# Heads of both quads in one strip of 32 rows ahead of the output projection of layers 2 and 3

## The diff under test

Of the mix products of quad 1 (in the three cases above, not for the last image) the stationary operand now begins 16 columns earlier in `v_pad`, so that its values land in rows 16 to 31 of the strip and its denominator in row 0. GpSimd multiplies each quad with a column of zeros and ones (`of_quad`) and adds the two, in four multiplications and two additions of 128 x 512, once the inverses are ready. `pick_b` has 24 rows and spreads the inverses of both quads in one product, so there are two spreads, two copies and two scalings in place of four, and they begin four steps later. The output product of a half is one, with `w_both`, whose rows are those of both quads' weights. The setup gains 17 small DMAs on SyncE's queue and five small VectorE operations.

```diff
-FINISHED = ["inv0", "inv1", "inv2", "inv3", "out0", "out1"]
+FINISHED = ["inv0", "inv1", "out0", "out1"]
...
-        inv_rows = [qp["h"][0:12, :], kp["h"][0:12, :]]
+        inv_rows = qp["h"][0:24, :]
...
@@ TensorE
             def spread_inverse(key, pick, count):
-                t["inv_landed"].n += 3 * (count // 2)
+                t["inv_landed"].n += 3 * QUADS
                 pe.wait_ge(S["inv_landed"], t["inv_landed"].so_far())
+                yield from idle(SCALE_STEPS * 2)
                 for i in range(count):
                     beside = use_beside(key, f"inv{i}")
-                    tiling(key)(beside, pick, inv_rows[i // 2][0:pick.shape[0], HALVES[i % 2]]).then_inc(S["beside_full"], 1)
+                    tiling(key)(beside, pick, inv_rows[:, HALVES[i]]).then_inc(S["beside_full"], 1)
...
                 for i, half in enumerate(HALVES):
                     beside = use_beside(key, f"out{i}")
-                    for g, weight in enumerate(weights):
-                        ins = tiling(key)(beside, weight, y[s][:, N * g + half.start:N * g + half.stop], g == 0,
-                                          g == len(weights) - 1)
-                    ins.then_inc(S["beside_full"], 1)
+                    tiling(key)(beside, weight, y[s][:, half]).then_inc(S["beside_full"], 1)
...
             def finish_mix(key, s, layer):
                 yield from idle(1 + DENOM_STEPS)
-                yield from spread_inverse(key, pick_b[:, :], 4)
-                yield from out_project(key, s, [w_out[layer][:, g, :] for g in range(QUADS)], 4)
+                pe.wait_ge(S["both_in"], 16 * (2 * 4 * QUADS + 1))
+                yield from spread_inverse(key, pick_b[:, :], 2)
+                yield from out_project(key, s, w_both[layer][:, :], 2)
...
+            def value_strip(s, c, head, last):
+                first = 32 * head - (0 if last else DIM[2] * (head // 4))
+                return v_pad[s][:, c, :, :].rearrange("p h d -> p (h d)")[:, first:first + 32]
...
-                    ins = pe.matmul(mix_ps[32 * h:32 * h + 32, :], v_pad[s][:, c, 4 * (u // 2) + h, :],
+                    ins = pe.matmul(mix_ps[32 * h:32 * h + 32, :], value_strip(s, c, 4 * (u // 2) + h, n >= SLOTS * sum(STEPS) - STEPS[3]),
...
@@ SyncE
+            for layer in (2, 3):
+                for h in range(4):
+                    for g in range(QUADS):
+                        start = at[f"out{layer}"] + C * g
+                        sp.dma_start(w_both[layer][32 * h + 16 * g:32 * h + 16 * g + 16, :],
+                                     p["weights"][32 * h:32 * h + 16, start:start + C]).then_inc(S["both_in"], 16)
+            sp.wait_ge(S["pick_ready"], 2)
+            sp.dma_start(by_head(pick_b[12:24, :])[:, :, 16:32], by_head(pick_all[:, :])[:, :, 16:32]).then_inc(S["both_in"], 16)
...
-                moves = [(y[s][16:128:32, N * g:N * g + N], slice(64 * g, 64 * g + 64), inv_rows[g]) for g in range(QUADS)]
+                moves = [(y[s][16 - 16 * g:128:32, N * g:N * g + N], slice(64 * g, 64 * g + 64), inv_rows[12 * g:12 * g + 12, :])
+                         for g in range(QUADS)]
...
@@ GpSimd
+            def merge_quads(s):
+                first, second = (y[s][:, N * g:N * g + N] for g in range(QUADS))
+                pool.wait_ge(S["inv_ready"], t["inv_ready"].next())
+                for half in HALVES:
+                    for g, quad in enumerate((first, second)):
+                        pool.tensor_tensor(quad[:, half], quad[:, half], of_quad[:, g:g + 1].broadcast_to([128, HALF]), ALU.mult).then_inc(S["merged"], 1)
+                    t["merged"].n += 2
+                    yield from idle(3)
+                pool.wait_ge(S["merged"], t["merged"].so_far())
+                for half in HALVES:
+                    pool.tensor_tensor(first[:, half], first[:, half], second[:, half], ALU.add).then_inc(S["merged"], 1)
+                    yield from idle(2)
+                t["merged"].n += 2
...
             def scale_mix(key, s, count):
                 for i in range(count):
                     yield
+                    if i == 0:
+                        pool.wait_ge(S["merged"], t["merged"].so_far())
                     pool.wait_ge(S["beside_taken"], t["beside_taken"].value(USE[key, f"inv{i}"]))
-                    pool.tensor_tensor(y[s][:, bank(i)], y[s][:, bank(i)], xn[:, HALVES[i % 2]], ALU.mult).then_inc(S["scaled"], 1)
+                    pool.tensor_tensor(y[s][:, bank(i)], y[s][:, bank(i)], xn[:, HALVES[i]], ALU.mult).then_inc(S["scaled"], 1)
...
             def finish_mix(key, s):
-                yield from idle(1 + DENOM_STEPS)
-                yield from scale_mix(key, s, 4)
+                yield from idle(7)
+                pool.wait_ge(S["pick_ready"], 2 + QUADS)
+                yield from merge_quads(s)
+                yield from idle(1 + DENOM_STEPS + SCALE_STEPS * 2 - 17)
+                yield from scale_mix(key, s, 2)
...
@@ ScalarE
             def finish_mix(key, s):
-                yield from idle(1 + DENOM_STEPS)
-                yield from spread_inverse(key, s, 4)
+                yield from idle(1 + DENOM_STEPS + SCALE_STEPS * 2)
+                yield from spread_inverse(key, s, 2)
...
@@ VectorE, setup
-                vec.tensor_copy(pick_b[:, :], w["pick"][0:12, :])
+                vec.memset(pick_b[:, :], 0.0).then_inc(S["vec_did"], 1)
+                vec.wait_ge(S["vec_did"], did.next())
+                vec.tensor_copy(by_head(pick_b[0:12, :])[:, :, 0:16], by_head(w["pick"][0:12, :])[:, :, 0:16]).then_inc(S["pick_ready"], 1)
+                vec.tensor_copy(pick_all[:, :], w["pick"][0:12, :]).then_inc(S["pick_ready"], 1)
+                for g in range(QUADS):
+                    vec.tensor_reduce(of_quad[:, g:g + 1], by_head(w["ident"])[:, :, 16 * g:16 * g + 16], AX.XY, ALU.max).then_inc(S["pick_ready"], 1)
```

More of the change, by code:

```diff
@@ L209 @@
 USE = {key: i + 1 for i, key in enumerate(USES)}
-ACT_READS = {"q0", "q1", "k0", "k1", "fc2", "gate0", "gate1", "inv0", "inv1", "inv2", "inv3"}
+ACT_READS = {"q0", "q1", "k0", "k1", "fc2", "gate0", "gate1", "inv0", "inv1"}
 READER = {(turn, name): "ACT" if name in ACT_READS or name in ("v0", "v1") and turn // SLOTS != 1 else "DVE"
@@ L349, in build @@
         v0_turned, v0_out = sb("v0_turned", [C, C]), sb("v0_out", [C, C])
-        ident_b, pick_b = sb("ident_b", [128, 128], BF16), sb("pick_b", [12, 128], BF16)
+        ident_b, pick_b = sb("ident_b", [128, 128], BF16), sb("pick_b", [24, 128], BF16)
+        pick_all = sb("pick_all", [12, 128], BF16)
+        by_head = lambda tile: tile.rearrange("p (h d) -> p h d", h=4)
+        of_quad = sb("of_quad", [128, QUADS])
+        w_both = {layer: sb(f"w_both{layer}", [C, C]) for layer in (2, 3)}
         power = sb("power", [C, 1])
@@ L383, in build @@
             q_wide_high=1, q_wide_low=1, k_wide_high=1, k_wide_low=1,
-            rows_landed=16, den_landed=16, inv_ready=1, inv_landed=16, pooled_ready=1, gain_ready=1, vec_did=1,
+            rows_landed=16, den_landed=16, merged=1, pick_ready=1, both_in=16, inv_ready=1, inv_landed=16, pooled_ready=1, gain_ready=1, vec_did=1,
             x0=16, x1=16, stored=16, columns_in=16, first_in=16, rest_in=16, derived_ready=1, power_ready=1, pads_ready=1,
@@ L533, in spread_inverse, with out_project @@
             def spread_inverse(key, pick, count):
-                t["inv_landed"].n += 3 * (count // 2)
+                t["inv_landed"].n += 3 * QUADS
                 pe.wait_ge(S["inv_landed"], t["inv_landed"].so_far())
+                yield from idle(SCALE_STEPS * 2)
                 for i in range(count):
                     beside = use_beside(key, f"inv{i}")
-                    tiling(key)(beside, pick, inv_rows[i // 2][0:pick.shape[0], HALVES[i % 2]]).then_inc(S["beside_full"], 1)
+                    tiling(key)(beside, pick, inv_rows[:, HALVES[i]]).then_inc(S["beside_full"], 1)
                     yield from idle(SCALE_STEPS)
-            def out_project(key, s, weights, scaled):
+            def out_project(key, s, weight, scaled):
                 yield from idle(OUT_STEPS - 4)
@@ L907, in _ @@
             sp.dma_start(weights[:, split:], p["weights"][:, split:]).then_inc(S["rest_in"], 16)
+            at = {n: sum(list(WEIGHTS.values())[:i]) for i, n in enumerate(WEIGHTS)}
+            for layer in (2, 3):
[6 more added lines that the diff above has]
+            sp.dma_start(by_head(pick_b[12:24, :])[:, :, 16:32], by_head(pick_all[:, :])[:, :, 16:32]).then_inc(S["both_in"], 16)
             sp.wait_ge(S["ones_ready"], 1)
@@ L1246, in spread_inverse @@
                     act.wait_ge(S["beside_full"], full.value(USE[key, f"inv{i}"]))
-                    if i >= 2:
-                        act.wait_ge(S["scaled"], t["scaled"].value(t["scaled"].n + i - 1))
-                    act.activation(xn[:, HALVES[i % 2]], beside_at[key, f"inv{i}"], ACT.Copy).then_inc(S["beside_taken"], 1)
```

(6 more changed lines are left out.)

## The computation

```python
def layer2(x):                        # b, t = 1024, c = 128
    xt = x.reshape(b, c, t).transpose(0, 2, 1)
    Qh, Kh, Vh = (split_heads(xt @ W + bias) for W, bias in qkv)     # 8 heads of 16
    A = softmax(einsum('bhqd,bhkd->bhqk', Qh, Kh) / sqrt(16))
    Y = einsum('bhqk,bhkd->bhqd', A, Vh).transpose(0, 2, 1, 3).reshape(b, t, c)
    return xt + Y @ Wo + bo

def layer3(xf):
    qkv = einsum('oc,bcl->bol', w_qkv, group_norm(xf)) + b_qkv       # 8 heads of 16
    weight = softmax(einsum('bct,bcs->bts', q * scale, k * scale))
    hid = einsum('bts,bcs->bct', weight, v).reshape(b, c, L)
    return xf + einsum('oc,bcl->bol', w_proj, hid) + b_proj
```

## The kernel as it stood

| what | before |
|---|---|
| median of 3 runs (lowest to highest) | 648.36 us (646.86 to 663.67) |
| profiled execution: its time, its span | 648.8 us, 647.0 us |
| TensorE busy | 594.6 us, 92% |
| VectorE busy | 499.5 us, 77% |
| ScalarE busy | 424.9 us, 66% |
| GpSimd busy | 76.0 us, 12% |
| chain that ended last | PE 66%, DVE 17%, issue 7%, ACT 5%, POOL 3%, DMA 2% |

### One profiled run, no edit

One profiled execution on the slowest core, in us unless ns is written; L12 is line 12 of the kernel. 1 busy time (PEld: TensorE's weight loads), 2 busy tenths in 40 slices (PEclk: granted clock), 3 DMA queues, 4 the chain that ended last, 5 costly groups with the idle time before them and its releaser, 6 DMA issues.

```text
span 647.0 us, 15412 instructions; the slowest of 8 cores (640.6 to 647.0 us)
## 1 busy us (share of the span) xinstructions
PE 594.6 (92%) x6619; PEld 247.1 (38%) x6619; DVE 499.5 (77%) x915; ACT 424.9 (66%) x546; POOL 76.0 (12%) x83
## 2 busy tenths in 40 slices
PE   4879999997899889999999999999999999999996
PEld 3535445342332222443333334343334343333432
DVE  3462445777688995889999788999887999999571
ACT  2464365777795335687777668676658776777782
POOL 3000030022060000041000304100301300001100
PEclk9999999898999989999999999999999999999998
DMA  5000024016062000052000003400000700000000
GB/s 164 0 2 1 1 109 151 0 49 212 1 151 48 2 2 1 3 138 64 3 2 7 3 2 92 109 3 4 6 3 21 178 3 2 3 8 3 3 33 33
DMA packets 12552, 26.10 MB, mean 40 GB/s; under 512 B 2980, under 2 KB 3236, under 8 KB 12356
## 3 DMA queue, kind: packets, MB, share of 16 engines
q1 hardware_dynamic: 12196, 25.04, 14.3%
q10 hardware_dynamic: 288, 0.08, 0.1%
HBM read 2.65 MB, written 1.05 MB: 6 GB/s over the span
## 4 chain that ended last, share of the span: by engine, by line
PE 66%; DVE 17%; issue 7%; ACT 5%; POOL 3%; DMA 2%; DVEq 0%; ACTq 0%; POOLq 0%
PE side_ps L474 21%; PE mix_ps L757 14%; PE score_ps L474 14%; DVE row_max L1525 8%; PE side_ps L479 3%; PE mix_ps L725 3%; DVE probs L1661 3%; PE score_ps L682 2%; PE score_ps L686 2%; ACT probs L1349 1%; ACT probs L1343 1%; PE mix_ps L746 1%; PE side_ps L725 1%; PE side_ps L711 1%; DMA k_wide<-k_low 1%
## 5 line engine op out<-in xcount | busy, mean ns | idle before, releaser
L1525 DVE TENSOR_REDUCE row_max<-side_ps 128x1 f32<-128x512 f32 x489 | 306.6, 681 | 32.6 <-PE side_ps L474 29.8
L1349 ACT ACTIVATE probs<-score_ps 128x1024 f32<-128x1024 f32 x256 | 249.4, 1022 | 84.6 <-PE score_ps L474 84.4
L474 PE MATMUL side_ps<-k_wide,q_wide 96*32 96x512 bf16 x1956 | 193.0, 382 | 7.2 <-DVE row_max L1525 4.9
L474 PE MATMUL score_ps<-q_wide,k_wide 98*32 98x512 bf16 x2048 | 178.5, 379 | 3.0 <-ACT probs L1349 2.8
L757 PE MATMUL mix_ps<-probs,v_pad 128*32 128x512 f32 x1024 | 132.8, 592 | 0.8 <-ACT probs L1349 0.8
L1343 ACT ACTIVATE probs<-probs,row_shift 128x1024 f32<-128x1024 f32 x68 | 77.9, 1146 | 53.2 <-DVE probs L1661 52.7
L1661 DVE TENSOR_SCALAR_CACHE_REDUCE probs<-score_ps 128x1024 f32<-128x1024 f32 x68 | 82.4, 1217 | 26.2 <-PE score_ps L686 15.6
L474 PEld LDWEIGHTS side_ps<-k_wide,q_wide 96*32 96x32 bf16 x1956 | 52.6, 95 | 107.3 <-DVE row_max L1525 47.7
L474 PEld LDWEIGHTS score_ps<-q_wide,k_wide 98*32 98x32 bf16 x2048 | 57.5, 97 | 79.4 <-issue 34.1
L686 PE MATMUL score_ps<-k_wide,q_wide 128*128 128x512 f32 x128 | 56.2, 515 | 8.7 <-DVE probs L1661 6.5
L757 PEld LDWEIGHTS mix_ps<-probs,v_pad 128*32 128x32 f32 x1024 | 32.3, 110 | 23.7 <-ACT probs L1349 3.5
(11 more groups left out here) (171 smaller groups left out, 521.5 us busy)
## 6 DMA issues: line engine op xcount, KB each, us to landing
q_wide<-q_high SPq DMA_DIRECT2D x20, 256.0 KB
k_wide<-k_high SPq DMA_DIRECT2D x20, 256.0 KB
q_wide<-q_high SPq DMA_DIRECT2D x4, 512.0 KB
k_wide<-k_high SPq DMA_DIRECT2D x4, 512.0 KB
q_wide<-q SPq DMA_DIRECT2D x4, 512.0 KB
k_wide<-k SPq DMA_DIRECT2D x4, 512.0 KB
weights_sb<-weights SPq DMA_DIRECT2D x1, 1168.0 KB, 11.3
x_in<-x SPq DMA_DIRECT2D x2, 512.0 KB, 7.5
```

What stands on the lines that cost most here:

```text
L474: ins = pe.matmul(tile[rows, :], left[:, rows], right, start=start, stop=stop, tile_position=(0, 32 * strip))
L1349: act.activation(probs[:, n % RING, :], score_ps[n % 2][:, :], ACT.Exp, scale=SCALE[layer]).then_inc(S["probs_ready"], 1)
L1525: vec.tensor_reduce(row_max[s][:, i:i + 1], tile[:, :], AX.X, ALU.max).then_inc(S["max_taken"], 1)
```

## Timing with the edit

The kernel now needs 1.0% less time.

The changed kernel takes 642.20 us in the median of 6 runs (641.55 to 644.66), the kernel before 648.78 us (also 6 runs). The ratio is 0.9897 with a 95% interval of 0.9874 to 0.992: 6.6 us or 1.0% faster, the interval being 5.2 to 8.2 us. The profiled execution took 641.96 us, its span is 640.2 us.

What follows compares the result with a forecast made beforehand. TensorE was taken to set the pace in three stretches; 2.38 us saved in each gives 7.1 us, taken as 6.4 us after losses at the norm and new waits: 642.0 us, 8 times in 10 between 639.5 and 646.0.

Steps and rivals of the forecast that it cites:

- TensorE sets the pace in these stretches: Three layer-exit stretches: TensorE busy 15.00 of 15 us in two, 21.71 of 22 us in the third; VectorE has 3.8 us or more spare.
- each stretch loses 0.66 us of spreads and 1.72 us of products, 2.38 us: On TensorE, two spreads at 0.33 us and two output products at 0.86 us go per stretch; 7.1 us over three.
- of 7.1 us some 0.7 us are lost at the norm and at new waits: Where the chain passes to VectorE for the norm behind the products, and at new waits, leaving 6.4 us gained.
- GpSimd's merge takes 7.6 us, ends near 359 us and just fits: Six 128x512 passes at 1.27 us after inverses ready at 351.24; spreads near 360, product waits until about 365.
- The rival of 656 us: GpSimd's broadcast operand doubles its passes, merge ends near 366.5, product waits some 5 us per stretch: 15 us against 7 saved.
- the setup's transfers and small operations are hidden: In the setup, the added transfers and small VectorE operations were expected to be hidden.
- forecast of 6.4 us: Whole-kernel gain: 7.1 us of TensorE time saved in three stretches, less some lost at the norm and new waits.

## Review

### Why the prediction was near the time, and which steps of it failed

The cause. In three stretches of the kernel one image leaves layer 2 or 3 while the other image's attention runs, and there TensorE sets the pace. In each of them the changed kernel issues two output products less and two spreads less (a spread is the product with `pick_b` that lays the inverse denominators over the rows). That is shown: with each of the remaining output products issued twice the kernel took 646.9 us, and with each of the remaining spreads issued twice as well 649.9 us, against 642.2 us changed and 648.6 us before in runs taken beside them (ratio 1.001, interval 0.9989 to 1.0031), while ScalarE's copies, the PSUM banks borrowed for such products and GpSimd's merge of the two quads (the six added passes) stayed as changed. ScalarE's 256 exponentials of layers 2 and 3 are the same in both kernels, and the time between two of them measures a stretch. By them the three stretches fell from 106.93 to 101.81 us, and came back to 106.12 and 106.97 us. The last agreement is in part chance: the three parts differ from those before by -0.10, +0.58 and -0.44 us. Between and behind the stretches the kernel is the same within 0.1 us.

The steps of the forecast of 642.0 us, one by one:

- That TensorE sets the pace in these stretches, so that its time is saved: this held, but only until VectorE took over. VectorE had 3.8 us of idle time in 15 us before, and 1.6 us after.
- That each stretch loses 0.66 us of spreads and 1.72 us of products, 2.38 us: the products were right (0.86 us each). A spread was put too low at 0.33 us. Before it there is a gap of 0.10 us more, which the row ahead of it shows (kernel before, core 0; eight such matmuls hold TensorE for 0.43 us, so the spread could begin at 351.81):

```profile
351.38 0.61 PE L474 MATMUL score_ps<-q_wide,k_wide 98*32 98x512 bf16 x8
351.91 0.40 PE L474 MATMUL side_ps<-q_high,pick_b 12*32 12x512 bf16 x4
352.24 0.40 PE L474 MATMUL side_ps<-k_wide,q_wide 96*32 96x512 bf16 x4
```

  So a spread costs 0.43 us and a stretch offers 2.58 us, 7.7 us in all, not 7.1. The Trainium skill, "TensorEngine Tiling (Array Packing)", section "Key Properties", says that a change of the tiling mode drains TensorE. The trace fits: a second spread right behind the first cost 0.22 us, with no group of another shape between them.
- That of 7.1 us some 0.7 us are lost at the norm and at new waits: this step failed, as 2.6 of the 7.7 us were lost. No loss shows at the norm in the changed kernel; there were three kinds of place. (1) In the first two stretches 0.30 us each: a cast of 128x16 on VectorE took 0.47 us in place of 0.17 us, until GpSimd's addition was done. With GpSimd's merge left out both stretches were 0.3 us shorter. The Trainium skill, "SBUF — State Buffer", section "SBUF: two separate sides", says that GpSimd and those operations of VectorE that use two ports or have two inputs in SBUF have one pair of ports between them, locked for whole instructions, and that the later one waits. The trace agrees: the cast ended 0.02 us behind the addition. (2) In the same stretches about 0.25 us each in two small gaps of TensorE at the first spread, where VectorE made maxima without a pause; a doubled first spread filled half of its time from them. No run takes these gaps away, so their cause is read from the rows alone. (3) Two waits of TensorE for VectorE's residual additions. One of 0.59 us is in the second stretch: two borrowings less shifted the rotation of banks, so that both products got bank 1, where before they had banks 2 and 0 (another bank by hand: 0.66 us shorter). One of 0.88 us is in the third, behind a reciprocal of 3.36 us (that division three points earlier: 1.07 us shorter, some 0.2 us of which the kernel before had lost too). 2.58 - 0.55, 2.58 - 1.14 and 2.58 - 0.88 are 2.03, 1.44 and 1.70 us; measured were 2.03, 1.36 and 1.73 us.
- That GpSimd's merge takes 7.6 us, ends near 359 us and just fits: it fitted. It took 6.6 us and ended at 357.96 us, and the scaling waited 3.2 us more for ScalarE. The rival of 656 us had the passes with the broadcast column take double; such a multiplication was not longer but shorter (1.04 us against 1.27 us). The rival also doubled all six passes, of which only four have that column.
- That the setup's transfers and small operations are hidden: nothing speaks against it. The median of the first exponential of layer 2 is 248.49 us before and 248.44 us after, but the cores of one execution lie 5 us apart there, so a microsecond would not be seen.

So the forecast of 6.4 us is near the 6.6 us measured in part by luck: the stretches gave 5.1 us on every core, 1.3 us less than forecast, and something that the forecast did not have gave 1.5 us more. In the profiled executions (647.0 and 640.2 us on the slowest core) it is the end of the slowest core. Three of eight cores before had a last part of 27.0 us in place of 25.4 us, among them the slowest one, and no core of the changed kernel did. The rows show a lower granted clock there: in the stretch from 10 to 5 us before its end core 0 had full clock, core 3 had 0.66, as it was at the lower of the two levels, 1.2 GHz, for a part of it; TensorE had been busy for 8.3 of the 10 us before the clock fell (kernel before; stretch, length, busy of PE, PEld, DVE, ACT, POOL, clock, DMA; core 0, then core 3):

```profile
630.60:635.60 5.00, 3.99 (x56) 2.22 (x56) 0.41 (x2) 0.61 (x2) 0.00 (x0) 1.00 0.05 18
```

```profile
625.90:635.90 10.00, 8.32 (x92) 2.81 (x84) 0.75 (x1) 6.02 (x7) 0.00 (x0) 1.00 0.08 28
634.80:639.80 5.00, 4.55 (x48) 2.82 (x48) 0.38 (x2) 0.20 (x1) 0.00 (x0) 0.66 0.01 3
636.00:639.00 3.00, 3.00 (x33) 1.58 (x37) 0.26 (x1) 0.00 (x0) 0.00 (x0) 0.50 0.00 0
```

Whether the change has a part in this is open. The end is the same work in both kernels. Of the variants, the one with doubled products had 4 such cores (26.7 to 27.0 us), the one with both doubled 3 (28.4 us), the one without the merge 2, and the two others none; for the other executions only each core's span and mean clock are on record. The mean over all cores fell by 5.8 us (643.6 us in 18 runs before, 637.8 us in 6 after), 0.7 us more than the stretches.

### What to carry to other kernels

Work taken from the engine that sets the pace pays only up to the room of the next engine: read that room in the stretch itself, and then ask which waits the shift creates, as here a third of the gross gain went into waits of under a microsecond each. Where buffers are given out by rotation, a change in the number of borrowings can shift later ones, so look for two neighbours that now have the same buffer. And compare two kernels by instructions that both have: the distance between numbered exponentials resolved 0.05 us on each core, where whole runs scattered by 3 us. Compare the parts one by one and not their sum alone: with all of TensorE's work put back the sum agreed within 0.1 us and two of its three parts did not.

### What the runs showed of the hardware that was not expected

- A small bf16 cast on VectorE was held by a running two-operand pass of GpSimd (0.47 us against 0.17 us), while beside the same passes a maximum over a bank of PSUM kept its 0.68 us, and a reduction of 128x32 to 128x16 right before the cast its 0.19 us.
- A multiplication of 128x512 on GpSimd took 1.04 us with a column broadcast along the row and 1.27 us with a full second operand.
- Near the end the granted clock fell from full to 0.50 on three cores of one execution (0.66 over 5 us) and stayed full on the other five, with the same instructions; it cost 1.6 us.
